# Rolled loops for TensorE and SyncE in the expert stage of an attention and mixture-of-experts kernel

### Which function is being tuned?

```python
x = x + attn(layernorm(x), Wq, Wk, Wv, Wo, bo)     # x: 16 x 256 x 128, 16 heads of 64
h = layernorm(x)
probs = sigmoid(h @ router_w.T + expert_bias)      # 160 experts
top_w, top_idx = top_k(probs, 8)
top_w = 2.5 * top_w / (sum(top_w) + 1e-9)
h1 = silu(einsum('th,eih->eti', h, w_gate))        # inner size 64
routed = einsum('eti,ehi->th', h1 * combine.T, w_down)
shared = silu(h @ w_gate_shared.T) @ w_down_shared.T
x = x + routed + shared
```

### What was edited?

Three Python loops that wrote out their turns become loops on the engine: two of SyncE (turns 1 to 5 and 7 to 17 of the ring) and one of TensorE (turns 1 to 17). The counter `it` is then a register, so waits and addresses that were constants are computed from it, and the branches for a counter that is no integer are taken: `wait_apart` and the second half of `load_y` move a value into a register and wait once more ahead of the wait. The matmuls, transposes, transfers and their order stay as they were.

```diff
             for r in range(RING):
                 load_group(r, r, True)
-            for it in range(1, LAG):
+            with sp.Fori(1, LAG) as it:
                 for r in range(RING):
                     load_group(RING * it + r, r, False)
             for r in range(RING):
                 load_group(RING * LAG + r, r, False)
                 if r % TB == TB - 1:
                     load_y(0, r // TB)
-            for it in range(LAG + 1, TURNS):
+            with sp.Fori(LAG + 1, TURNS) as it:
                 for r in range(RING):
                     load_group(RING * it + r, r, False)
                     if r % TB == TB - 1:
...
             experts(0, range(RING), True)
-            for it in range(1, TURNS):
+            with pe.Fori(1, TURNS) as it:
                 experts(it, range(RING), False)
             experts(TURNS, range(REST), False)
```

### What did one profiled run look like?

One profiled execution on the slowest core, in us unless ns is written; L12 is line 12 of the kernel. 1 busy time (PEld: TensorE's weight loads), 2 busy tenths in 40 slices (PEclk: granted clock), 3 DMA queues, 4 the chain that ended last, 5 costly groups with the idle time before them and its releaser, 6 DMA issues. The chain is left out here.

```text
span 1382.1 us, 35189 instructions
## 1 busy us (share of the span) xinstructions
PE 1002.1 (73%) x10638; PEld 780.1 (56%) x10638; DVE 841.2 (61%) x2913; ACT 781.0 (57%) x2460; POOL 847.0 (61%) x1155
## 2 busy tenths in 40 slices
PE   5999889888988898889884666465655565564561
PEld 4787677666776676667762354343444444453450
DVE  4579788788878888888887332232334344344345
ACT  5888678767777777677772134343443444343341
POOL 3335777777667767777776745545456555555554
PEclk9999999999999999999997655555555565555555
DMA  8006300000000000122215222222334334334335
GB/s 289 2 40 277 148 24 24 23 25 22 24 23 23 23 23 23 49 82 80 80 52 218 88 72 78 68 68 73 93 86 134 100 101 131 106 101 125 111 101 168
DMA packets 74557, 116.74 MB, mean 84 GB/s; under 512 B 11760, under 2 KB 55728, under 8 KB 72048
## 3 DMA queue, kind: packets, MB, share of 16 engines
q1 hardware_dynamic: 56816, 79.19, 18.2%
q0 software_dynamic: 17664, 36.47, 7.8%
HBM read 56.84 MB, written 58.77 MB: 84 GB/s over the span
## 5 line engine op out<-in xcount | busy, mean ns | idle before, releaser
L879 POOL DMA_INDIRECT tok_y<-y_b,to_u x296 | 301.4, 1018 | 259.6 <-ACT y_b L740 171.7
L1199 DVE COPY w_b<-w_all 128x192 f32 x888 | 166.8, 264 | 335.1 <-remote 188.3
L863 POOL DMA_INDIRECT slot_x<-xrow,slot_p x256 | 257.9, 1007 | 83.5 <-issue 82.2
L820 POOL TENSOR_SCALAR p_sb<-p_sb,rinv 128x256 f32<-128x256 f32 x384 | 192.0, 511 | 168.4 <-DVE rinv L1102 168.2
L679 ACT ACTIVATE p_sb<-psS,negmax 128x256 f32<-128x256 f32 x512 | 236.3, 477 | 93.0 <-DVE negmax L1112 78.1
L622 PE MATMUL psS<-xbT,w_b 128*64 128x32 f32 x2368 | 164.7, 287 | 48.4 <-issue 41.4
L622 PEld LDWEIGHTS psS<-xbT,w_b 128*64 128x64 f32 x2368 | 144.5, 212 | 88.0 <-issue 83.8
L1112 DVE TENSOR_REDUCE negmax<-psS 128x2 f32<-128x512 f32 x256 | 163.9, 681 | 25.6 <-PE psS L421 19.8
L611 PE MATMUL psT<-ident,xb 128*128 128x128 f32 x296 | 83.1, 430 | 105.2 <-DMA xb<-slot_x 94.5
L471 PE MATMUL psT<-ident,p_sb 128*128 128x128 f32 x1024 | 138.3, 278 | 23.9 <-POOL p_sb L820 23.9
L456 PE MATMUL psO<-pT_sb,v_sb 128*64 128x256 f32 x1024 | 144.1, 404 | 2.7 <-ACT pT_sb L286 2.7
(11 more groups left out here) (182 smaller groups left out, 2315.6 us busy)
## 6 DMA issues: line engine op xcount, KB each, us to landing
xb<-slot_x SPq DMA_DIRECT2D x74, 260.0 KB
yg<-tok_y SPq DMA_DIRECT2D x32, 512.0 KB
w_all<-in_wgd_dram SPq DMA_DIRECT2D x16, 960.0 KB
slot_x<-zero SPq DMA_DIRECT2D x7, 2080.0 KB
slot_x<-zero SPq DMA_DIRECT2D x1, 5200.0 KB, 26.4
tok_y<-y_b,to_u POOLq DMA_INDIRECT x296
slot_x<-xrow,slot_p POOLq DMA_INDIRECT x256
out_dram<-x_res SPq DMA_DIRECT2D x32, 64.0 KB
```

What stands on the lines that cost most here:

```text
L820: pool.tensor_scalar(pq, pq, rinv[:, (g - 1) % 2, k // 2, k % 2:k % 2 + 1], 1.0, ALU.mult, ALU.mult).then_inc(s["pn_ok"], 1)
L863: pool.indirect_dma_start(slot_x, bass.IndirectOffsetOnAxis(ap=slot_p[:, i, j:j + 1], axis=0), xrow[:, i, j, :], None).then_inc(scat[i], 16)
L879: pool.indirect_dma_start(tok_y, bass.IndirectOffsetOnAxis(ap=to_u[:, r, k:k + 1], axis=0), y_b[:, r, k, :], None).then_inc(back[r], 16)
L1199: m = dve.tensor_copy(w_b[:, r % WR, first + i, :], w_all[:, bass.ds(e, 1), :].rearrange("p o i -> p (o i)"))
```

### What were the times without the change?

| | before |
|---|---|
| median of 3 runs | 1384.43 us (1382.73 to 1384.81) |
| profiled execution, its own time | 1384.43 us |
| its span in the trace | 1382.1 us |
| TensorE matmul busy | 1002.1 us (73%) |
| VectorE, ScalarE, GpSimd busy | 841.2, 781.0, 847.0 us |
| instructions in the trace | 35189 |
| granted TensorE clock, 0 to 760 us | 0.97 |
| granted TensorE clock, 900 to 1300 us | 0.52 to 0.57 |

### Did it help?

The edit cost 0.63% of the run time.

| | before | after |
|---|---|---|
| median | 1384.62 us (4 runs, 1382.73 to 1387.05) | 1394.10 us (4 runs, 1391.18 to 1394.94) |
| ratio | 1 | 1.0063, 95% interval 1.0042 to 1.0086 |
| profiled execution, its own time | 1384.43 us | 1398.62 us |
| its span | 1382.1 us | 1396.4 us |

The changed kernel is 9.5 us slower by the medians, and the ratio of the runs is 1.0063. The execution that was profiled lies 4.5 us above its median, so lengths read from this one trace overstate the difference.

The account below looks back on a forecast made before the run. The prediction took the expert stage to be bound by waits between engines, none fully busy. It added 14 us for TensorE and 7 us for SyncE to 1384 us, about 1405 us, range 1365 to 1440.

Parts of the forecast that it names:

- Slower, not faster: Whole kernel: forecast 1405 us, with chances of 0.58 for slower, 0.27 for faster and 0.15 for within 0.2%.
- ring of waits: Expert stage, some 540 us for 74 groups: no engine fully busy; TensorE waits for rows, ScalarE and VectorE for TensorE's semaphores.
- TensorE's loop costs 14 us: TensorE, expert stage: about ten register operations a group, estimated 0.6 us; about a third exposed over 68 groups, 14 us.
- SyncE's loop costs 7 us: SyncE, late row loads behind token store and load: 0.5 us more for registers in about 15 of 21 waits, 7 us.
- The branch is hidden: Loop branches of SyncE and TensorE: expected to cost nothing visible, since both engines mostly stand ahead at a wait.
- The rival, that the issue gaps and the late semaphores come from fetching straight-line code: TensorE's gaps (36.8 us), ScalarE's remote waits (109.8 us): on-chip loop code halves them, about 1315 us; faster had chance 0.27.

### Why the prediction had the direction right and the size wrong

The kernel took 1394.10 against 1384.62 us, a ratio of 1.0063, and the main cause is SyncE. With SyncE's two loops alone the kernel took 1.0052 of the time before (interval 1.0033 to 1.0070), with TensorE's loop alone 0.9996 (0.9976 to 1.0015). In its loop SyncE runs about eight more instructions between the store of a finished token tile, which starts on VectorE's sum, and the next load of rows for TensorE; the load of the next token tile lies between the two. That way grew from 1.12 to 2.46 us on average over 22 tiles. Eight plain waiting instructions put there without any loop gave 1.0048 (1.0029 to 1.0066), and the same eight ahead of the store 1.0008 (0.9997 to 1.0018).

- **Slower, not faster: right.** The forecast argued that counters in registers add work to sequencers (the part of an engine that waits, branches and issues) that stand on a ring of waits. On SyncE that is what happened; on TensorE the work was added and did not show in the time.
- **TensorE's loop costs 14 us: this step failed.** The forecast took ten register operations a group at the 60 ns that ScalarE needs, 0.6 us, and left a third exposed. The trace of the changed kernel has fewer than four a group, 29 to 64 ns each and some 0.13 us together by their records, and one branch of 207 ns in a turn of four groups. The measured effect of the loop alone is a ratio of 0.9996, so minus 0.6 us, and by its interval at most 2.1 us. What is added vanishes among TensorE's waits for rows (87.5 us in 21) and for semaphores that come microseconds late; that these waits hide it is argued from their size, while that it does not reach the time is measured. This one term is larger than the miss: without it the forecast would have been 1391 us against the measured 1394 us.
- **SyncE's loop costs 7 us: right in its sum, wrong in its parts.** The forecast put 0.5 us on each of 15 exposed loads and let all of it arrive. Measured, each of 22 loads goes out 1.34 us later in the changed kernel, 29.5 us in all, and with SyncE's loops alone (2.48 us, so 1.36 later, 29.9 us in all) 0.52% of 1386 us arrive, 7.2 us: about a quarter. The delay is larger and its share smaller than forecast, and that the two cancel to 7 us is luck. The delay has two parts. At SyncE's ordinary pace most records are 28 to 46 ns long but mostly start 60 to 80 ns apart, and one register operation takes 163 ns: six of the 22 tiles have no step of 0.7 us, and they take 1.60 to 2.06 us from store to row load, 1.91 on average. In the other 16 one to four steps take 0.7 us each, and they take 1.79 to 3.99 us, 2.67 on average.
- **The branch is hidden: right for TensorE.** There the whole loop, with 17 branches of 207 ns, cannot be told from zero. For SyncE the branch was not measured by itself; eight plain instructions without one cost what its loops cost. From 800 us on the fetches fall from 40 packets to 5 with TensorE alone in a loop, and stay at 40 with SyncE alone in loops. The difference of 0.58 MB over 17 turns is about 35 KB of TensorE's code a turn, and a refetch of the body in each turn would have kept the packets near 40. The Trainium skill, in "Runtime: NRT & Kernel Launch", section "Instruction fetch mechanics", says that a taken branch whose target is outside the current window of two pages forces a fetch, and gives TensorE 128 KiB, refilled in blocks of 16 KiB. The trace agrees with the 128 KiB, into which the body fits. With a window of two such blocks, 32 KiB, this body would have been fetched in every turn, and here the measurement decides against that.
- **The rival, that the issue gaps and the late semaphores come from fetching straight-line code: refuted.** With TensorE's loop alone the fetched volume from 800 us on fell from 0.66 to 0.08 MB, the gaps on the gates went from 36.8 to 40.1 us, ScalarE's remote wait from 109.8 to 114.3 us, and the time stayed.

What stays open is what holds SyncE at 0.7 us a step. In one tile with 24 instructions put ahead of the token load and 24 behind it, the first ones crept from 1058.5 to 1067 us, while ScalarE waited 8.33 us for a semaphore of TensorE whose matmuls had ended in the records at 1058.98 us; the second ones, after it, started every 60 ns. GpSimd's scatters of outputs fill the same stretch, up to 1065.76 us, and over that whole trace 151 of 154 steps of 0.7 us overlap such scatters, against 274 of 742 short ones. In the changed kernel all 35 such long steps do, but so do 125 of the 134 short ones, so only the heavier dose tells them apart. A common cause is suggested by this and was not tested; no run moved or removed the scatters.

How the delay reaches the time is open too. TensorE's waits for loaded rows rose only from 83.8 to 87.5 us (85.4 with SyncE's loops alone), and clearly only with the 24 instructions twice, to 273.6 us, where the kernel took 1513.74 instead of 1386.16 us and 58% of the 220 us of delay arrived. How the 7.2 us are shared out over the ring of waits was not resolved, as one trace varies by 3 us in a stretch of 171 us. Nor was it tried to issue the row loads ahead of the store, or to make only one of the two loads late.

### What carries over to other kernels?

Before costing a rolled loop, look at each engine for what its instructions stand between: behind an event and ahead of the transfer that the next stage waits for they make that transfer late one by one, and here about a quarter of the delay reached the time; ahead of a wait that is long anyway eight of them cost at most 0.18%. Price them by the time from one start to the next on that engine, in that stage, the long steps included, and not by the median length of a record or by another engine's. The loop on TensorE, which has late data ahead of it here, cost nothing measurable and makes the program much shorter.

### What was not expected of the hardware?

- SyncE's sequencer has two speeds in this stage: one instruction every 60 ns, with records of 28 ns, for waits that are already met, and one to three per 0.7 us in stretches of several microseconds. With 24 such instructions put ahead of the token load and 24 behind it, 2.9 us per tile at the pace of 60 ns, the delay was 10.0 us, and the kernel took 1513.74 instead of 1386.16 us.
- A semaphore of TensorE can be felt 8 us after the recorded end of the matmul that raises it (1058.98 to 1067.41 us; such ends are modelled), so "remote" in this profile's waits does not mean another core: the program has one.
- The gaps of TensorE between gate matmuls recur in steps of the same length as SyncE's 0.7 us. Before the change, from 949 us on:

```profile
950.03 0.32 PE L622 MATMUL psS<-xbT,w_b 128*64 128x32 f32 x5 [0.41 <-issue]
950.77 0.34 PE L622 MATMUL psS<-xbT,w_b 128*64 128x32 f32 x5 [0.42 <-issue]
951.51 0.35 PE L622 MATMUL psS<-xbT,w_b 128*64 128x32 f32 x5 [0.40 <-issue]
```

Five records per 0.74 us. Such gaps stand at both levels of the granted clock: 0.97, so mostly the upper level of 2.4 GHz, from 950 to 952 us, and 0.50, the lower level of 1.2 GHz, from 958 to 962 us, where the step was 0.73 us too.
